# Cluster logits turned by four transposes a tile with the halves added on VectorE, in place of products with a folding matrix

**Profile.** How to read it: one execution, slowest core, us unless ns; L and a number is a source line. 1 busy time by engine, 2 the same in 40 slices (tenths; PEclk the granted TensorE clock), 3 DMA queues, 4 the chain that set the end, 5 groups by cost and what they waited for, 6 DMA issues and landing times.

```text
span 1312.2 us, 20584 instructions
## 1 busy us (share of the span) xinstructions
PE 1302.6 (99%) x6885; PEld 1114.9 (85%) x6885; DVE 714.6 (54%) x1375; ACT 575.9 (44%) x1073; POOL 232.6 (18%) x255
## 2 busy tenths in 40 slices
PE   8999999999999999999999999999999999999998
PEld 6888888888888888888888888888888888888887
DVE  5656545664466455665456555664456544554453
ACT  3544434553354434553355434454254434443452
POOL 5123112221122211231121311221021101220000
PEclk7999999999999999999999999999999999999999
DMA  5554334543354434543354434534254433551494
GB/s 160 191 167 133 118 93 147 159 126 97 101 176 127 122 94 136 148 144 91 99 165 137 131 95 131 151 115 129 83 162 134 126 93 108 161 172 56 149 339 154
DMA packets 130950, 177.86 MB, mean 136 GB/s; under 512 B 50525, under 2 KB 67550, under 8 KB 128798
## 3 DMA queue, kind: packets, MB, share of 16 engines
q1 hardware_dynamic: 120094, 148.76, 36.9%
q0 software_dynamic: 10752, 27.80, 7.1%
HBM read 152.38 MB, written 24.12 MB: 134 GB/s over the span
## 4 chain that ended last, share of the span: by engine, by line
PE 98%; DMA 1%; DVE 1%; issue 0%; ACT 0%; POOL 0%; DVEq 0%; POOLq 0%
PE bank L1211 31%; PE bank L1212 31%; PE bank L1213 30%; PE bank L1228 1%; PE bank L1315 1%; PE bank L1229 1%; PE bank L1330 1%; PE bank L1317 1%; PE bank L1401 1%; DMA mixw<-cond_w,subj_row 1%; PE bank L1336 0%; PE bank L1341 0%; DVE da_lo L915 0%; ACT da_hi L736 0%; DMA subj_i<-subj_rows 0%
## 5 line engine op out<-in xcount | busy, mean ns | idle before, releaser
L667 POOL DMA_INDIRECT b_raw<-b_gu,lora_now x176 | 169.8, 965 | 920.4 <-DVE bup_lo L915 857.7
L1211 PE MATMUL bank<-act_hi,wdown_hi 128*128 128x512 f32 x352 | 141.7, 402 | 0.0
L1211 PE MATMUL bank<-x_hi,wgate_hi 128*128 128x512 f32 x352 | 139.6, 397 | 0.0
L1211 PE MATMUL bank<-x_hi,wup_hi 128*128 128x512 f32 x352 | 138.4, 393 | 0.0
L1212 PE MATMUL bank<-x_lo,wup_hi 128*128 128x512 f32 x352 | 137.7, 391 | 0.0
L1212 PE MATMUL bank<-act_lo,wdown_hi 128*128 128x512 f32 x352 | 137.7, 391 | 0.0
L1212 PE MATMUL bank<-x_lo,wgate_hi 128*128 128x512 f32 x352 | 137.7, 391 | 0.0
L1213 PE MATMUL bank<-act_hi,wdown_lo 128*128 128x512 f32 x352 | 137.4, 390 | 0.0
L1213 PE MATMUL bank<-x_hi,wgate_lo 128*128 128x512 f32 x352 | 137.3, 390 | 0.0
L1213 PE MATMUL bank<-x_hi,wup_lo 128*128 128x512 f32 x352 | 137.1, 390 | 0.0
L736 ACT ACTIVATE wup_hi<-w_raw 128x512 fp32r<-128x512 f32 x88 | 55.6, 632 | 167.7 <-PE bank L1213 167.7
(11 more groups left out here) (267 smaller groups left out, 3154.7 us busy)
## 6 DMA issues: line engine op xcount, KB each, us to landing
w_raw<-w SPq DMA_DIRECT2D x264, 256.0 KB, 2.7
ag_raw<-a_gu SPq DMA_DIRECT2D x128, 64.0 KB
d_raw<-x_cols SPq DMA_DIRECT2D x32, 256.0 KB, 4.9
x_scratch<-d_raw SPq DMA_DIRECT2D x32, 256.0 KB, 2.2
x_raw<-x_rows SPq DMA_DIRECT2D x30, 256.0 KB, 2.8
d_scratch<-d_raw SPq DMA_DIRECT2D x7, 1024.0 KB, 5.0
ad_raw<-a_dn SPq DMA_DIRECT2D x128, 48.0 KB, 1.8
ad_raw<-a_dn SPq DMA_DIRECT2D x128, 40.0 KB
```

The source lines that it names most:

```text
L667: nc.gpsimd.indirect_dma_start(b_raw[:, a, w, :], None, b_gu, bass.IndirectOffsetOnAxis(lora_now[:, rows.par, w:w + 1], 0), element_offset ...
L1211: nc.tensor.matmul(out, w[0], x[0], start=first, stop=False, skip_group_check=True)
```

**Starting point.**

| | value |
|---|---|
| median of three runs | 1312.47 us (1311.18 to 1312.94) |
| profiled execution, own time | 1313.97 us |
| profiled execution, span | 1312.2 us |
| TensorE matmul busy | 1302.6 us (99%) |
| VectorE busy | 714.6 us (54%) |
| ScalarE busy | 575.9 us (44%) |
| GpSimd busy | 232.6 us (18%) |
| share of TensorE in the chain that ended last | 98% |
| mean granted TensorE clock | 0.995 |

**Task.**

```python
x = input.reshape(-1, shape[-1])                       # 4096 x 512
dots = jax.nn.softmax(x @ centroids.T / TEMPERATURE, axis=-1)   # 64 clusters
hits = dots > THRESHOLD
query_sel = jnp.any(hits, axis=1)
cluster_sel = jnp.any(hits, axis=0)
row_sel = cluster_sel[assignments]
dense = x @ weight.T + bias
out = jnp.where(query_sel[:, None] & row_sel[None, :], dense, 0)
```

**Modification.**

`cl_turn` becomes four transposes of 128x128 against the identity, which leave high and low halves side by side (all 512 columns of `spare`). VectorE adds the halves from PSUM into `cl`, and takes the maximum and the difference from `cl` in SBUF. The folding matrix `fold_ct` goes.

```diff
-                logits = spare[:, 0:BLK * CL].rearrange("p (b n) -> p b n", b=BLK)
+                halves = spare[:].rearrange("p (b m n) -> p b n m", b=BLK, m=2)
                 dve.wait_ge(pe["cl_turn"], t.count(1, 1))
-                link(nc.vector.tensor_reduce(cl_stat[:, 0, :], logits, AX.X, ALU.max), 1)
-                nc.vector.tensor_tensor(cl[:], logits, wide(cl_stat[:, 0, :]), ALU.subtract).then_inc(spare_free, 1)
+                link(nc.vector.tensor_reduce(cl[:], halves, AX.X, ALU.add), 1)
+                link(nc.vector.tensor_reduce(cl_stat[:, 0, :], cl[:], AX.X, ALU.max), 2)
+                nc.vector.tensor_tensor(cl[:], cl[:], wide(cl_stat[:, 0, :]), ALU.subtract).then_inc(spare_free, 1)
...
-                        nc.vector.tensor_tensor(fold_ct[:], ident[0:2 * CL, 0:CL], ident[0:2 * CL, CL:2 * CL], ALU.add)\
                             .then_inc(fold_made, 1)
...
                         for b in range(BLK):
-                            mm = nc.tensor.matmul(spare[:, b * CL:(b + 1) * CL], cl_t[:, b * P:(b + 1) * P],
-                                                  fold_ct[:], start=True, stop=True)
+                            mm = nc.tensor.transpose(spare[:, b * P:(b + 1) * P], cl_t[:, b * P:(b + 1) * P],
+                                                     ident[:])
                         mm.then_inc(pe["cl_turn"], 1)
```

More of the change, by code:

```diff
@@ L265, in adaln_ffn_kernel @@
         fold_rt = sb("fold_rt", [2 * NR, NR])
-        fold_ct = sb("fold_ct", [2 * CL, CL])
         e_index = hw[0:2 * QUAD, 0:P].rearrange("p (e r) -> p e r", e=E)
@@ L979, in link @@
                     ins.then_inc(cl_step, 1)
-                    dve.wait_ge(cl_step, t.count(5, n))
+                    dve.wait_ge(cl_step, t.count(6, n))
                 def wide(x):
                     return x.unsqueeze(2).to_broadcast([P, BLK, CL])
-                logits = spare[:, 0:BLK * CL].rearrange("p (b n) -> p b n", b=BLK)
+                halves = spare[:].rearrange("p (b m n) -> p b n m", b=BLK, m=2)
                 dve.wait_ge(pe["cl_turn"], t.count(1, 1))
-                link(nc.vector.tensor_reduce(cl_stat[:, 0, :], logits, AX.X, ALU.max), 1)
-                nc.vector.tensor_tensor(cl[:], logits, wide(cl_stat[:, 0, :]), ALU.subtract).then_inc(spare_free, 1)
+                link(nc.vector.tensor_reduce(cl[:], halves, AX.X, ALU.add), 1)
+                link(nc.vector.tensor_reduce(cl_stat[:, 0, :], cl[:], AX.X, ALU.max), 2)
+                nc.vector.tensor_tensor(cl[:], cl[:], wide(cl_stat[:, 0, :]), ALU.subtract).then_inc(spare_free, 1)
                 dve.wait_ge(cl_exp, t.count(1, 1))
[L990 to L993, removed]
+                link(nc.vector.tensor_reduce(cl_stat[:, 1, :], cl[:], AX.X, ALU.add), 3)
+                link(nc.vector.reciprocal(cl_stat[:, 2, :], cl_stat[:, 1, :]), 4)
+                link(nc.vector.tensor_tensor(cl[:], cl[:], wide(cl_stat[:, 2, :]), ALU.mult), 5)
+                link(nc.vector.tensor_tensor(cl_best[:], cl_best[:], cl[:], ALU.max), 6)
             def mix_blocks(t, j):
@@ L1032, in serve @@
                         dve.wait_ge(pool_const, 7)
-                        nc.vector.tensor_tensor(fold_rt[:], ident[0:2 * NR, 0:NR], ident[0:2 * NR, NR:2 * NR], ALU.add)
-                        nc.vector.tensor_tensor(fold_ct[:], ident[0:2 * CL, 0:CL], ident[0:2 * CL, CL:2 * CL], ALU.add)\
+                        nc.vector.tensor_tensor(fold_rt[:], ident[0:2 * NR, 0:NR], ident[0:2 * NR, NR:2 * NR], ALU.add)\
                             .then_inc(fold_made, 1)
@@ L1167, in _ @@
             serve(body_steps(Tile(0, TILES - 1), None))
-            dve.wait_ge(cl_step, 5 * TILES)
+            dve.wait_ge(cl_step, 6 * TILES)
             nc.vector.tensor_reduce(best_1, cl_best[:].rearrange("p b c -> p c b"), AX.X, ALU.max).then_inc(sel_step, 1)
```

**After the run.** Change in run time: -0.22%.

The kernel with the transposes takes 1310.26 us (median of 22 runs, 1308.89 to 1312.82), the kernel before 1313.34 us beside it. The ratio is 0.9978, with a 95% interval from 0.9971 to 0.9984: 0.22% faster, or 3.08 us between the medians. The prediction said 1310.3 us, on a sum of -2.2 us.

A forecast was written before the change was run, and what follows sets the result against it. TensorE, busy 99% of the span, was taken to bound the kernel. Seven tiles gaining 0.36 us each (2.5 us) and a last tile ending 0.3 us later gave -2.2 us, so 1310.3 us, range 1308.6 to 1311.9 us.

The forecast's parts named there:

- sum of -2.2 us: Whole kernel: seven tiles gain 2.5 us, the end of the last tile loses 0.3 us; -2.2 us or 0.17%.
- The likeliest outcome: Whole kernel: time within 0.2% of before, chance 0.54, against 0.38 for faster by over 0.2% and 0.08 for slower.
- The gain per tile: TensorE in `cl_turn`: the next product starts 0.36 us earlier in each tile, 0.45 us after the group's start, not 0.81.
- the price of the new transposes: TensorE in `cl_turn`: four transposes with weights of 128 columns estimated at 0.45 us, against 0.36 us for those with 64.
- The last tile: End of the last tile: VectorE's chain starts 0.36 us earlier but is 0.68 us longer, so the end moves 0.32 us later.
- the body absorbs VectorE's sums: Seams between tiles: sums of 0.68 us should fit where VectorE idles 0.92 us waiting for ScalarE, costing nothing.
- The strongest way to be slower: All eight tiles: longer VectorE work reaches TensorE, 0.68 - 0.36 us each, together +2.6 us, so 1315.1 us; slower had chance 0.08.

**Why the prediction was right, and which of its terms were not.**

The forecast was 1310.3 us and the time 1310.26 us. The mechanism was right; the sum of -2.2 us was too small beside the measured -3.08 us, for two reasons that add up. The closeness of the time itself owes something to its base: the forecast started from 1312.47 us, and the later runs of the kernel before have a median of 1313.34 us. From that base the same sum gives 1311.1 us, still in the range; that it came within 0.1 us is luck. The likeliest outcome was put at within 0.2% (chance 0.54); the measured gain of 0.22%, with an interval from 0.16 to 0.29%, lies across that bound.

**The cause of the gain is that TensorE makes four passes in the turn where it made eight.** TensorE is busy 99% of the span, so nearly all of the time that it spends in the turn counts. A float32 product with the folding matrix runs as two passes, a transpose as one; the turn, from the start of the first pass to the start of the next product, shrinks from 0.81 us to 0.36 us. Two runs show that it is the count: with the transposes done twice, eight passes again, the kernel took 1313.47 us, as much as before (1313.36 us beside it); and with the folding products kept but their operands rounded, so that each is one pass, it took 1310.13 us, as little as with the transposes.

**The gain per tile was put at 0.36 us and is 0.41 us.** The step that was mis-sized is the price of the new transposes. The row that the forecast went by was for four transposes with weights of 64 columns, 0.36 us, and 0.09 us was added because the new weights have 128 columns. Nothing had to be added: the new ones take 0.36 us as well. That makes 0.45 us less in the turn; from tile to tile 0.41 us arrive (1009.41 us for seven tiles before, 1006.55 us after), and the other 0.04 us are lost later in the tile, where TensorE has no listed wait; why is not shown.

**The last tile was said to lose its gain, and it kept it.** The forecast read a wait of 0.3 us of TensorE for `x_lo` as one at the end of the last tile, behind the cluster softmax, and charged 0.68 - 0.36 = 0.32 us there. The summary of waits gives no place. In the timeline of the kernel before, that wait stands in the start, where no cluster work has been done:

```profile
44.09 0.36 PE L1211 MATMUL bank<-x_hi,da_hi 128*128 128x256 f32 x1 [0.29 <-DVE x_lo L915]
```

From the last turn to the last matmul the change saves 0.40 us (75.46 to 75.06 us). The idea behind the charge was not empty, though: VectorE's chain after the last softmax does come close to TensorE. VectorE's first dense output, and the product that may not start before it, in the kernel before and then in the kernel after:

```profile
1244.32 0.75 DVE L1198 SCALAR_TENSOR_TENSOR hw<-bank,ad_raw,hw 128x512 f32<-128x512 f32 x1 [0.89 <-ACT hw L897]
...
1245.96 0.39 PE L1211 MATMUL bank<-x_hi,base_hi 128*128 128x512 f32 x1
```

```profile
1241.47 0.75 DVE L1197 SCALAR_TENSOR_TENSOR hw<-bank,ad_raw,hw 128x512 f32<-128x512 f32 x1 [0.89 <-ACT hw L896]
...
1242.54 0.39 PE L1210 MATMUL bank<-x_hi,base_hi 128*128 128x512 f32 x1
```

Start and duration of the output give its end. The room shrinks from 0.89 us (1245.07 to 1245.96) to 0.32 us (1242.22 to 1242.54), and stays positive. Whether the sums alone would use it up is open. In the trace of the kernel before with the sums added, it is gone: the product starts 0.05 us after the output's end, and the way from the last turn to the last matmul is 0.26 us longer. But there VectorE also idled 1.26 us ahead of that output, where the other traces have 0.89 us, and what held it is not shown. With the sums and the transposes done twice, so eight passes as before, 0.27 us of room were left and that way took 75.49 us, as before (75.46 us).

**That the body absorbs VectorE's sums was right.** They take 0.69 us, where the row of the front end said 0.68 us. With the sums added alone to the kernel before, seven tiles took 1009.44 us against 1009.41 us; with the sums left out beside the transposes, 1006.49 us against 1006.55 us. The strongest way to be slower, 0.32 us in each tile or 1315.1 us in all, did not occur.

The Trainium skill, "TensorE: Matmul & The Clock Gate", section "Back-to-back issue gap", states that the spacing of matmuls with their own weight loads is set by both, about 81 ns for each at 128 columns. The order of size agrees: 0.36 us for four transposes is 90 ns each, and a further four cost 0.43 us, 108 ns each. The same page, in its section "Part 4: PE-mode transpose", tells of about 275 ns for a 128x128 transpose of bf16 within a kernel. The records here say 272 ns for float32, and with 90 ns for each of four, this trace shows how little of that holds TensorE up.

**What to carry to other kernels.**

On an engine that is hardly ever idle, price small matmuls by the number of passes and by the spacing of starts, not by the durations of the records; here their columns (64 or 128) made hardly any difference. Count the records of a line per execution, and a float32 product that runs as two can be worth replacing. A total in a list of waits has no place until the timeline gives it one: look up where a wait stands before it carries a term. When work moves to an engine with slack, look for the one place where its chain is close to the busy engine, here behind the last tile, and measure the room that is left there.

**What the runs showed that was not expected.**

Columns hardly mattered at this size. Four passes that move 64 columns past a weight load of 128 columns held the next product off for 0.37 us, four that move 128 columns for 0.36 us, and four that move 128 past a load of 64 also for 0.36 us. In groups of eight it was 0.81 us with 64 columns and 0.79 us with 128.
